# A decoder kernel on eight cores: five reorderings in row attention, norm, key projection and routed experts

### What is the reference?

```python
x = _layernorm(x + L0_attn(x));  x = _layernorm(x + L0_xattn(x, ctx));  x = _layernorm(x + L0_ffn(x))
# L1_attn: 32 query heads in 8 groups, one key and value head of 128 each
q, k = rope(x @ Wq.T), rope(x @ Wk.T);  v = x @ Wv.T
attn = softmax(where(causal, q @ k.T / sqrt(128), -inf))
x = _layernorm(x + (attn @ v) @ Wo.T)
# L1_xattn: keys and values from ctx alone
K, V = ctx @ Wk + bk, ctx @ Wv + bv
x = _layernorm(x + softmax(Q @ K.T / sqrt(16)) @ V @ Wo + bo)
# L1_ffn: one shared expert and 16 routed ones, two per token
h = silu(x @ w1 + b1) * (x @ w2 + b2)
x = _layernorm(x + sum_e gate[e] * (h_e @ w3_e + b3_e) + shared)
```

### Which lines change?

- Row attention: the last group's scores come right after the cross keys, ahead of both halves of output 5. Then attended group 6, the cross values, the last turn, half of output 6, the last attended group, the other half, output 7. The filler ahead of output 7 is gone. ScalarE takes the last exponential ahead of turned probabilities 6, and splits the last output weights around turned probabilities 7; VectorE takes the low half of attended group 6 after the last inverse.
- Norm of layer 1's attention: a square root of a constant into an unused tile, ahead of the masked keys.
- Routed experts: the last step's biases are added ahead of the low half of the step before.
- First cross attention: the last of four chunks of the key projection comes after the first turn.

```diff
--- before.py
+++ after.py
@@ -180,7 +180,7 @@
         self.core, self.nc, self.i = core, core.nc, i
         sb = lambda n, shape: ctx.enter_context(core.nc.sbuf_tensor(f"{name}_{n}", shape, F32))
         self.stats, self.mv = sb("stats", [P, 6]), sb("mv", [P, 2])
-        self.neg_half, self.dev, self.rstd, self.newton, self.unused = [sb(n, [P, 1]) for n in ("neg_half", "dev", "rstd", "newton", "unused")]
+        self.neg_half, self.dev, self.rstd, self.newton, self.unused, self.idle = [sb(n, [P, 1]) for n in ("neg_half", "dev", "rstd", "newton", "unused", "idle")]
         self.step, self.dev_done, self.normed, self.turned, self.x_front_done, self.x_back_done = core.norm_semaphores
         self.out, self.turn_banks = core.bank[:, out_bank, :], [core.bank[:, b, 0:P] for b in turn_banks]
         self.out_done = out_done
@@ -210,6 +210,10 @@
             part = slice(k * P, (k + 1) * P)
             nc.vector.tensor_scalar(x[:, part], self.out[:, part], self.mv[:, 0:1], self.rstd[:, 0:1],
                                     ALU.subtract, ALU.mult).then_inc(self.normed, 1)
+
+    def prepare(self, act):
+
+        self.nc.scalar.activation(self.idle[:], self.core.eps[:], ACT.Sqrt)
 
     def root(self, act, after=None):
 
@@ -695,11 +699,13 @@
                                source[:, k, :], start=k == 0 and f == 0, stop=k == KC - 1, skip_group_check=True)
         return mm
 
-    def project_keys(self, pe):
+    def project_keys(self, pe, chunks=range(KC)):
 
         core = self.core
         pe.wait_ge(core.ctx_loaded, 16)
-        self.project_turned(pe, 0, self.wk, core.ctx_raw).then_inc(self.k_done, 1)
+        mm = self.project_turned(pe, 0, self.wk, core.ctx_raw, chunks)
+        if chunks[-1] == KC - 1:
+            mm.then_inc(self.k_done, 1)
 
     def project_values(self, pe, chunks=range(KC), features=range(KC)):
         core, bank = self.core, self.core.bank
@@ -1154,27 +1160,30 @@
         project(0)
         project(1)
         pe.wait_ge(self.mask_rounded, 1)
-        for g in range(GROUPS):
+        last = GROUPS - 1
+        for g in range(last):
             scores(g)
             if g + 2 < GROUPS:
                 project(g + 2)
-            elif g + 2 == GROUPS:
+            else:
                 pe.wait_ge(self.rope_read, GROUPS)
                 pe.wait_ge(self.v_done, GROUPS)
                 cross.project_keys(pe)
+                scores(last)
             if g == 0:
                 core.residual(pe, bank[:, 7, :], True)
             else:
                 output(g - 1, [0])
-            if g == GROUPS - 1:
-                output(g - 1, [1])
-                cross.project_values(pe)
             turn_probs(g)
-            if 1 <= g < GROUPS - 1:
+            if g > 0:
                 output(g - 1, [1])
             attend(g)
-        core.busy(pe, 6, 5)
-        output(GROUPS - 1)
+        cross.project_values(pe)
+        turn_probs(last)
+        output(last - 1, [0])
+        attend(last)
+        output(last - 1, [1])
+        output(last)
 
     def scalar(self, act, cross):
         nc, bank, stream = self.nc, self.core.bank, self.core.stream
@@ -1198,18 +1207,31 @@
         nc.scalar.copy(self.ident_r[:], self.core.ident[:]).then_inc(self.mask_rounded, 1)
         read_v(0)
         read_v(1)
-        for g in range(GROUPS):
-            if g > 0:
-                read_attended(g - 1)
+        def exponent(g):
             act.wait_ge(self.shifted, g + 1)
             nc.scalar.activation(self.prob[:, g % 2], self.prob[:, g % 2], ACT.Exp, scale=float(HD) ** -0.5).then_inc(self.exp_done, 1)
-            for n in self.wo[g]:
-                stream.high(act, n)
+
+        def read_probT(g):
             act.wait_ge(self.prob_turned, g + 1)
             wait(act, self.av_done, 2 * (g - 1))
             nc.scalar.copy(self.probT[:, g % 2].rearrange("p j n -> p (j n)"), bank[:, 5, 0:2 * P]).then_inc(self.probT_done, 1)
+
+        last = GROUPS - 1
+        for g in range(last):
+            if g > 0:
+                read_attended(g - 1)
+            exponent(g)
+            for n in self.wo[g]:
+                stream.high(act, n)
+            if g == last - 1:
+                exponent(last)
+            read_probT(g)
             if g + 2 < GROUPS:
                 read_v(g + 2)
+        read_attended(last - 1)
+        stream.high(act, self.wo[last][0])
+        read_probT(last)
+        stream.high(act, self.wo[last][1])
         read_attended(GROUPS - 1)
 
     def attended(self, oT, g):
@@ -1238,7 +1260,7 @@
         rope(0)
         rope(1)
         for g in range(GROUPS):
-            if g > 0:
+            if 0 < g < GROUPS - 1:
                 low_attended(g - 1)
             scores = bank[:, 4, 0:QPG * SB].rearrange("p (h n) -> p h n", h=QPG)
             dve.wait_ge(self.scores_done, g + 1)
@@ -1251,6 +1273,8 @@
             dve.wait_ge(self.total_done, g + 1)
             wait(dve, self.prob_ready, g - 1)
             nc.vector.reciprocal(self.inv[:, g % 2], self.total[:, g % 2]).then_inc(self.inv_done, 1)
+            if g == GROUPS - 1:
+                low_attended(g - 1)
             for n in self.wo[g]:
                 stream.low(dve, n)
             if g + 2 < GROUPS:
@@ -1427,10 +1451,12 @@
                                                      op0=ALU.mult, op1=ALU.mult)
             ins.then_inc(self.hid_done, 1)
 
+        def low_weights(s):
+            for block in self.w3[s]:
+                self.core.stream.low(dve, block)
+
         def low_hidden(s):
             n = self.columns(s)[1]
-            for block in self.w3[s]:
-                self.core.stream.low(dve, block)
             dve.wait_ge(self.hT_hi_done, s + 1)
             nc.vector.tensor_tensor(self.hT_lo[:, s % 2, 0:n], bank[:, 4 + s % 2, 0:n], self.hT_hi[:, s % 2, 0:n].bitcast(F32),
                                     ALU.subtract).then_inc(self.hT_lo_done, 1)
@@ -1460,10 +1486,16 @@
         ranks(self.masked[:], E1, self.rank[:])
         link(nc.vector.scalar_tensor_tensor(out=self.gate[:], in0=self.rank[:], scalar=1.5, in1=self.score[:],
                                             op0=ALU.is_lt, op1=ALU.mult))
+        low_weights(0)
         low_hidden(0)
+        last = self.STEPS - 1
         for s in range(1, self.STEPS):
-            biased(s)
+            if s < last:
+                biased(s)
             product(s)
+            low_weights(s)
+            if s + 1 == last:
+                biased(last)
             low_hidden(s)
 
     def gpsimd(self, pool, norm_before):
@@ -1529,8 +1561,9 @@
             @block.tensor
             def _(pe):
                 attn0.tensor(pe)
-                cross0.project_keys(pe)
+                cross0.project_keys(pe, (0, 1, 2))
                 norm_a0.turn(pe, (0, 1))
+                cross0.project_keys(pe, (3,))
                 cross0.tensor(pe, norm_a0)
                 core.busy(pe, 0, 9)
                 norm_x0.turn(pe, (0, 1))
@@ -1557,6 +1590,7 @@
                 norm_f0.root(act, ACT.Exp)
                 norm_f0.front(act)
                 attn1.scalar(act, cross1)
+                norm_a1.prepare(act)
                 cross1.scalar_keys(act)
                 norm_a1.root(act, ACT.Exp)
                 norm_a1.front(act)
```

### What does the profiler show before the change?

How to read it: one execution, slowest core, us unless ns; L and a number is a source line. 1 busy time by engine, 2 the same in 40 slices (tenths; PEclk the granted TensorE clock), 3 DMA queues, 4 the chain that set the end, 5 groups by cost and what they waited for, 6 DMA issues and landing times. The chain is left out here.

```text
span 368.0 us, 6400 instructions; the slowest of 8 cores (361.2 to 368.0 us)
## 1 busy us (share of the span) xinstructions
PE 341.3 (93%) x2624; PEld 257.9 (70%) x2624; DVE 200.9 (55%) x376; ACT 143.7 (39%) x253; POOL 41.3 (11%) x43
## 2 busy tenths in 40 slices
PE   6899999989999999989899989999999899999983
PEld 5899987865565669745559978888877756444562
DVE  0134344579645444675353677677655483845663
ACT  1133343166453433464321344433436545323450
POOL 0000000110000003133100322212202131000000
PEclk9899999999999999978999999999999999999999
DMA  7999989325407639710366987888897723697700
GB/s 166 327 309 311 319 248 317 138 64 170 168 8 281 240 122 349 255 77 2 114 204 169 252 325 240 280 283 255 198 370 126 289 104 114 176 284 253 260 0 28
DMA packets 23532, 75.39 MB, mean 205 GB/s; under 512 B 4416, under 2 KB 4928, under 8 KB 23248
## 3 DMA queue, kind: packets, MB, share of 16 engines
q1 hardware_dynamic: 23360, 74.72, 63.4%
q10 hardware_dynamic: 144, 0.26, 0.4%
HBM read 74.71 MB, written 0.26 MB: 204 GB/s over the span
## 5 line engine op out<-in xcount | busy, mean ns | idle before, releaser
L106 DVE TENSOR_TENSOR w_lo<-w_raw,w_hi 128x1024 fp32r<-128x1024 f32 x45 | 55.5, 1264 | 14.8 <-ACT w_hi L101 14.6
L101 ACT CAST w_hi<-w_raw 128x1024 fp32r<-128x1024 f32 x45 | 45.5, 1046 | 10.0 <-DMA w_raw<-in_weights_dram 9.7
L155 PE MATMUL banks<-w_raw,xT 128*128 128x512 f32 (+2 forms) x96 | 38.8, 553 | 0.1
L343 PE MATMUL banks<-xT,w_raw 128*128 128x128 f32 x256 | 31.4, 284 | 4.3 <-DMA xT<-in_xqT_dram 4.3
L343 PEld LDWEIGHTS banks<-xT,w_raw 128*128 128x128 f32 x256 | 31.2, 201 | 5.1 <-DMA xT<-in_xqT_dram 4.5
L1097 PE MATMUL banks<-xT,w_raw 128*128 128x128 f32 x256 | 30.7, 278 | 1.4 <-DVE l1a_by_sin L1230 1.3
L1097 PEld LDWEIGHTS banks<-xT,w_raw 128*128 128x128 f32 x256 | 29.3, 192 | 2.0 <-DVE l1a_by_sin L1230 1.5
L155 PEld LDWEIGHTS banks<-w_raw,xT 128*128 128x128 f32 x96 | 17.3, 190 | 18.6 <-issue 16.7
L412 PE MATMUL banks<-l0a_u,w_raw 128*128 128x512 f32 x64 | 28.7, 593 | 0.1
L548 DVE TENSOR_TENSOR l0a_qT_lo<-banks,l0a_qT_hi 128x512 fp32r<-128x512 f32 x8 | 5.5, 692 | 39.0 <-ACT l0a_qT_hi L498 39.0
L412 PEld LDWEIGHTS banks<-l0a_u,w_raw 128*128 128x128 f32 x64 | 12.0, 189 | 13.4 <-issue 12.8
(11 more groups left out here) (206 smaller groups left out, 643.1 us busy)
## 6 DMA issues: line engine op xcount, KB each, us to landing
w_raw<-in_weights_dram SPq DMA_DIRECT2D x128, 512.0 KB, 6.6
f_b<-in_f_b_dram SPq DMA_DIRECT2D x2, 1152.0 KB, 11.2
l0a_xkT<-in_xkT_dram SPq DMA_DIRECT2D x4, 512.0 KB, 13.5
w_raw<-in_weights_dram SPq DMA_DIRECT2D x3, 256.0 KB, 9.4
x_bo<-in_x_bo_dram SPq DMA_DIRECT2D x2, 256.0 KB, 7.2
xT<-in_xqT_dram ACTq DMA_DIRECT2D x1, 256.0 KB, 10.1
x<-in_x_rows_dram SPq DMA_DIRECT2D x1, 256.0 KB, 15.7
ctx_raw<-in_ctxT_dram SPq DMA_DIRECT2D x1, 256.0 KB, 14.6
```

The source lines that it names most:

```text
L101: self.nc.scalar.copy(self.w_hi[:, m % SPLIT_SLOTS, 0:w], self.raw[:, n % RAW_SLOTS, 0:w]).then_inc(self.hi_done, 1)
L106: dve.tensor_tensor(self.w_lo[:, m % SPLIT_SLOTS, 0:w], self.raw[:, n % RAW_SLOTS, 0:w], self.w_hi[:, m % SPLIT_SLOTS, 0:w].bitcast(F32), ...
L155: mm = pe.matmul(out, x[:, k, :], self.stream.columns(blocks[k // per_block], col, col + n), start=start and k == 0, stop=stop and k == KC ...
L343: mm = pe.matmul(bank[:, g % 2, h * P:(h + 1) * P], stream.columns(n, col, col + HD), core.xT[:, k, :], start=k == 0 and h == 0, stop=k == ...
```

### How long did it take before?

| | before |
|---|---|
| time, median of 3 runs | 368.72 us (366.96 to 385.34) |
| the profiled execution | 370.04 us |
| its span on the slowest core (core 5) | 368.0 us |
| spans of the 8 cores | 361.2 to 368.0 us |
| TensorE matmul busy | 341.3 us (93%) |
| VectorE, ScalarE busy | 200.9 us (55%), 143.7 us (39%) |
| low half of a weight block, VectorE, L106 | 1264 ns, 45 times |
| high half of a weight block, ScalarE, L101 | 1046 ns, 45 times |
| start of the last step's output, chain of waits | 359.44 us |

### What was predicted before the run?

TensorE, 93% busy, was taken to bound the kernel wherever the change acts. Savings of 2.0 + 0.5 + 0.2 + 0.1 = 2.8 us off 368.72 us gave 366.0 us, range 364.0 to 368.3 us.

### Did it help?

Change in run time: -0.57%.

The changed kernel takes 365.58 us (median of 10 runs), the kernel before 367.72 us (10 runs, the three of the prediction among them). The ratio is 0.9943, 95% interval 0.9917 to 0.9968: 1.2 to 3.1 us less of some 367 us. The range of the prediction holds it.

What follows compares the result with a forecast made beforehand.

Steps and rivals of the forecast that it cites:

- row attention's end: End of row attention: real work laid under two TensorE waits and filler, 2.3 us, other engines late by 0.3: 2.0 us saved.
- The root's table: Norm behind row attention: loading the square root's table ahead of the masked keys removes 0.5 us from the norm's chain.
- The last step: Routed experts' last step: the 1.03 us wait for the last product goes, mostly moving ahead of the last output; 0.2 us won.
- The first keys: First cross attention, keys around the first turn: at most the 0.25 us wait behind it goes, counted as 0.1 us.
- The feared other side: Slower end, about 370 us: early square root adds two 1.28 us table loads and ScalarE's new order stalls TensorE.

### Why was the prediction right?

Forecast were 366.0 us and 2.8 us saved, with four terms; measured were 365.58 us against 367.72 us, ratio 0.9943 (0.9917 to 0.9968), and in the traces 2.94 us on every core. That the figures come so close is in part luck: of the two small terms one was 0.16 us too high and the other 0.23 us too low, and the 2.8 us were taken off 368.72 us, a median of three runs that ten runs put 1.0 us lower.

**The main cause is row attention's end, 2.09 of the 2.94 us.** The forecast was that the last scores ahead of two outputs lay real work under two waits and the filler, 2.3 us in all, that the other engines would be late by some 0.3 us, and that 2.0 us would go. From the matmuls that project the cross attention's keys inside row attention to the statistics of the norm behind it, the kernel before takes 18.8 us and the changed one 16.7 us on all eight cores. With this part of the change alone the stretch is 16.7 us, with everything but this part 18.8 us. Two short waits for VectorE are left. By the starts of the matmuls the first of them costs 0.37 us (the output starts 0.51 us after the turn of the probabilities, where the output before it takes 0.14) and the second next to nothing (0.24 us against 0.23). What pays is the cover, not the early scores: with the scores moved and all else as before the stretch grows to 19.7 us, since TensorE then waits in full for ScalarE and VectorE to split the attended values of group 6, the last but one of eight (1.44 us instead of 0.50). Nor is it the early softmax by itself: in the kernel before the last probabilities lie ready 1.25 us before TensorE turns them (277.80 and 279.05 us). Nor is it the absence of filler: with the filler alone taken out the stretch is 18.8 us on three cores and 20.3 us on five, whose clock fell.

**The root's table** was forecast at 0.5 us: mean and variance ready, root 0.5 us later behind a table load. Measured are 0.48 us, from the norm's statistics to the root 1.43 to 0.95 us, and as much with row attention's old end.

**The last step** was forecast at 0.2 us of a 1.03 us wait, the rest turning into a wait ahead of the last output. The mechanism is right: the wait for the product went, and one of 0.96 us for the low half of the hidden values came. When, on top of the whole change, only the order of ScalarE and VectorE was altered, so that the hidden values go between the two weight blocks, the stretch from the turn of step 3's hidden values to the final statistics fell from 10.69 to 9.55 us. The size was off, 0.04 us: the forecast set VectorE's end at 359.2 against a start of the last output of 359.44 us, but that figure is the chain's, whose pieces run from end to end; in the timeline VectorE is done at 359.07 and the matmul starts at 359.27 us. The start itself came 0.14 us earlier, and 0.11 us of that went at the restart behind the new wait (0.34 us to the second matmul instead of 0.23).

**The first keys** were forecast at 0.1 us, at most the 0.25 us wait, since the turn might wait for rows. Measured are 0.33 us, more than the bound. The turn does wait, 0.18 us, but the old wait was worth more than its 0.25 us of idle time. From the start of the turn to what follows were 0.63 us (142.21 to 142.84), now 0.40 (139.97 to 140.37). And a wait costs about 0.1 us more at the restart: the eight matmuls behind it took 0.99 us from the first start to the next instruction's (142.84 to 143.83), and 0.90 us (141.26 to 142.16) without a wait.

**The feared other side**, two more table loads and a stall by ScalarE's new order, didn't come. Both kernels load 11 tables on every core. The last exponential starts at 270.76 us, and the turned probabilities behind it are copied at 271.09 us, long before TensorE needs them at 272.31 us.

**What stays open:** whether the whole 2.94 us arrive in the time of the slowest core. The time's interval, 1.2 to 3.1 us, holds it, but the medians differ by 2.1 us, and the eight runs of the changed kernel behind the ratio spread over 362.7 to 367.2 us. The start of the first keys (134.9 to 137.3 us over its cores) and the clock in the first cross attention, below, both vary by more than the change's parts, and both lie outside the diff.

### What carries over to other kernels?

Where one engine waits for a chain over others and back, put independent work that exists anyway under each such handover, and look at what covered it before you move a piece away: the early scores alone cost 0.93 us. Before a wait is priced, walk the in-order queues of the other engines to their next handover: of the 1.03 us wait in the last step 0.04 us were won, as the hidden values stood behind weights. Filler that covers a wait can go when real work takes its place; taken out by itself it cost 1.5 us up to the norm's statistics, and 1.0 us up to its root, on five of eight cores.

### What did the runs show of the hardware?

The clock is less settled than the work. Without the filler, TensorE waited 0.46 and 1.44 us ahead of the last output on all cores alike; five fell to the lower level for some 3 us and three did not.

Between the mixed keys (the first cross attention's keys times a mixing matrix) and the matmuls in row attention that project the second cross attention's keys, where no part of the change lies, five of eight cores lose 2.7 us in both kernels (121.4 against 118.7 us). TensorE's waits do not tell which: ahead of the place it waits 0.54, 0.68 and 0.86 us on core 1 of the kernel before, which loses them, and 0.54, 0.68 and 0.85 us on core 0, which does not. The windows of the changed kernel, core 0 and core 3:

```profile
core 0: us, PE busy (x) PEld busy (x) DVE busy (x) ACT busy (x) POOL busy (x), PEclk, DMA share, GB/s
...
160.00:165.00 5.00, 4.71 (x38) 2.54 (x34) 2.15 (x4) 2.39 (x5) 1.04 (x1) 0.50 0.00 0
```

```profile
core 3: us, PE busy (x) PEld busy (x) DVE busy (x) ACT busy (x) POOL busy (x), PEclk, DMA share, GB/s
...
160.00:165.00 5.00, 4.53 (x63) 2.73 (x60) 3.46 (x8) 2.58 (x6) 1.48 (x2) 1.00 0.01 3
```

The granted clock (the third figure from the end) is 0.50 on one core and 1.00 on another in the same stretch of the same program; why the clock falls on one and not on the other, no run here shows. With the start of the first keys this spreads the spans of cores that run the same program, by 4 us in the changed kernel (359.5 to 363.6 us), more than the whole change is worth.
